# The order of work in the attention steps of a transformer layer: row maxima, token transposes and latents

**Profile.** One profiled execution on the slowest core, in us unless ns is written; L12 is line 12 of the kernel. 1 busy time (PEld: TensorE's weight loads), 2 busy tenths in 40 slices (PEclk: granted clock), 3 DMA queues, 4 the chain that ended last, 5 costly groups with the idle time before them and its releaser, 6 DMA issues.

```text
span 560.8 us, 7724 instructions
## 1 busy us (share of the span) xinstructions
PE 523.9 (93%) x2324; PEld 398.1 (71%) x2324; DVE 404.6 (72%) x1158; ACT 417.6 (74%) x729; POOL 132.3 (24%) x160
## 2 busy tenths in 40 slices
PE   5788998998998978999999999999999999999993
PEld 3456666666665656888887888888888888888782
DVE  3676687686686946867967967976977877876744
ACT  3276767767764558897897887887987988888862
POOL 5223542543543202011211201202202102112021
PEclk9999999999999979999999999999999999999997
DMA  6630000000000000000000000000000000000001
GB/s 189 234 97 2 2 1 0 1 2 0 1 1 1 0 3 2 0 0 20 19 0 19 3 15 19 0 19 19 0 19 19 0 19 19 0 19 19 0 20 38
DMA packets 19096, 11.75 MB, mean 21 GB/s; under 512 B 897, under 2 KB 17666, under 8 KB 19074
## 3 DMA queue, kind: packets, MB, share of 16 engines
q1 hardware_dynamic: 19074, 11.48, 6.8%
HBM read 7.28 MB, written 4.19 MB: 20 GB/s over the span
## 4 chain that ended last, share of the span: by engine, by line
PE 83%; DVE 7%; POOL 3%; ACT 3%; issue 2%; DMA 1%; POOLq 0%; SPq 0%
PE ps_h L1172 41%; PE ps_yt L1004 9%; PE ps_g L1172 5%; PE ps_y L1172 5%; PE ps_u L1172 5%; PE ps_prep L950 3%; PE ps_prep L1017 3%; PE ps_s L986 2%; PE ps_s L988 2%; PE ps_max L966 2%; POOL w_lo L362 2%; DVE row_max L684 1%; PE ps_max L972 1%; DVE max_junk L680 1%; PE ps_y L1222 1%
## 5 line engine op out<-in xcount | busy, mean ns | idle before, releaser
L1172 PE MATMUL ps_h<-h_hi,w_hi 128*128 128x512 f32 x512 | 204.5, 399 | 1.7 <-ACT h_full L542 1.1
L1172 PE MATMUL ps_h<-h_lo,w_hi 128*128 128x512 f32 x512 | 202.2, 395 | 0.0
L1172 PEld LDWEIGHTS ps_h<-h_hi,w_hi 128*128 128x128 f32 x512 | 96.2, 188 | 25.8 <-DVE h_lo L789 1.7
L1172 PEld LDWEIGHTS ps_h<-h_lo,w_hi 128*128 128x128 f32 x512 | 96.3, 188 | 22.0
L356 POOL TENSOR_TENSOR ln_rstd<-ln_var,minus_half 128x8 f32<-128x8 f32 (+1 forms) x19 | 27.9, 1468 | 246.8 <-DVE ln_var L250 246.8
L783 DVE SCALAR_TENSOR_TENSOR h_full<-ps_u,scales,gate 128x512 f32<-128x512 f32 x64 | 47.7, 748 | 48.8 <-ACT gate L531 48.7
L1004 PE MATMUL ps_yt<-probs,xa 128*128 128x512 f32 (+1 forms) x192 | 78.3, 504 | 2.9 <-POOL probs L345 2.8
L542 ACT ACTIVATE h_full<-ps_h,scales 128x512 f32<-128x512 f32 x64 | 44.1, 689 | 31.1 <-PE ps_h L1172 22.6
L435 ACT ACTIVATE probs<-ps_s 128x512 f32<-128x512 f32 (+1 forms) x96 | 45.5, 493 | 24.7 <-PE ps_s L988 23.7
L794 DVE TENSOR_TENSOR h_lo<-h_full,h_hi 128x512 fp32r<-128x512 f32 x64 | 44.0, 702 | 17.8 <-ACT h_hi L547 17.8
L799 DVE TENSOR_TENSOR h_lo<-h_full,h_hi 128x512 fp32r<-128x512 f32 x64 | 43.6, 685 | 16.8 <-ACT h_hi L558 16.8
(11 more groups left out here) (111 smaller groups left out, 936.7 us busy)
## 6 DMA issues: line engine op xcount, KB each, us to landing
out_dram<-x_sb SPq DMA_DIRECT2D x16, 256.0 KB, 2.3
x_sb<-x_dram SPq DMA_DIRECT2D x7, 512.0 KB, 3.7
w_raw<-w_mlp_t_dram SPq DMA_DIRECT2D x1, 2816.0 KB, 12.0
x_sb<-x_dram SPq DMA_DIRECT2D x2, 256.0 KB, 3.1
w_basis<-w_basis_dup_t_dram SPq DMA_DIRECT2D x1, 64.0 KB, 3.1
w_v_sb<-w_v_dram SPq DMA_DIRECT2D x1, 64.0 KB
w_o_sb<-w_o_t_dram SPq DMA_DIRECT2D x1, 64.0 KB
w_vx<-b_v_dram SPq DMA_DIRECT2D x1, 0.5 KB
```

The costliest lines, as they stand in the source:

```text
L1172: ins = pe.matmul(bank, w[:, chunk, cols], h[:, k, :], start=(k == 0 and n == 0), stop=(k == len(weights) - 1 and n == len(passes) - 1))
```

**Old kernel.**

| | before |
|---|---|
| median of 3 runs | 560.94 us (558.56 to 563.17) |
| the profiled execution: its own time / its span | 562.68 us / 560.8 us |
| granted clock, mean | 0.988 |
| PE busy | 523.9 us (93%) |
| VectorE (DVE) busy | 404.6 us (72%) |
| ScalarE (ACT) busy | 417.6 us (74%) |
| GpSimd (POOL) busy | 132.3 us (24%) |
| PE, DVE, ACT, POOL busy in 100 to 120 us | 19.14, 15.13, 14.64, 7.86 us |

**Computes.**

```python
# x: (8, 1024, 128) f32; R = 64 latents, 16 heads that share one score matrix
def attention(x, W_basis, W_v, b_v, W_o, b_o):
    latent = x @ W_basis.T                                   # (B, T, 64)
    v = x @ W_v.T + b_v
    scores = einsum('bqr,bkr->bqk', latent, latent) / sqrt(64)
    att = softmax(where(causal, scores, -inf))
    return (att @ v) @ W_o.T + b_o                           # the same att for every head
def ffn(x):                                                  # ternary weights, 128 -> 512
    h = silu((x @ w1.T) * s1) * ((x @ w2.T) * s2)
    h = gelu((h @ h1.T) * sh1); h = gelu((h @ h2.T) * sh2)
    return (h @ w3.T) * s3
x = x + layernorm(attention(layernorm(x)))
x = x + layernorm(ffn(layernorm(x)))
```

**Patch.** PE opens a step with both `latents` of the next batch, and ends it with `attend` 9, a transpose, `attend` 10 and 11, a transpose, and then the layout of the maxima. The other three engines' orders follow: ScalarE rounds the latents ahead of the first exponentials, and rounds weights at the end of the step; VectorE takes the statistics of batch b+3 at the end of the step in place of those of b+2 at its start; GpSimd copies the latents first, and does the weights and the power of batch b+3 last. Projections 2 and 3 of the batch before go to `ps_max`. The sign of the maximum moves into the row of ones. The bank arguments of `project` and `copy_o` become tensors; the same calls behind the steps are only rewritten.

```diff
@@ -367,28 +367,29 @@
             rstd1(1)
             for j in range(GT):
                 causal(0, j)
+            rstd1(2)
             for b in range(B):
+                if b + 1 < B:
+                    copy_hm(b + 1, 0)
                 if b > 0:
                     causal(b, 0)
                     causal(b, 1)
-                if b + 2 < B:
-                    rstd1(b + 2)
-                elif b + 2 == B:
-                    rstd_both(0)
-                if b > 0:
                     causal(b, 2)
                     causal(b, 3)
                 if b + 1 < B:
-                    copy_hm(b + 1, 0)
                     copy_hm(b + 1, 1)
                 if b > 0:
                     rstd_post(b - 1)
                 causal(b, 4)
-                for k in w_at[b]:
-                    lo_weights(k)
                 causal(b, 5)
                 causal(b, 6)
                 causal(b, 7)
+                for k in w_at[b]:
+                    lo_weights(k)
+                if b + 3 < B:
+                    rstd1(b + 3)
+                elif b + 3 == B:
+                    rstd_both(0)
 
 
             def add_y(g):
...
@@ -480,50 +482,56 @@
             copy_max_row(0, 1, ps_max)
             for b in range(B):
                 n = b + 1
+                if n < B:
+                    round_lat(n, 0)
                 if b > 0:
                     exp(b, 0)
+                if n < B:
+                    round_lat(n, 1)
+                if b > 0:
                     exp(b, 1)
-                    copy_o(b - 1, 2, 0)
-                    copy_o(b - 1, 3, 1)
+                    copy_o(b - 1, 2, ps_max[:, 0, :] if n < B else ps_prep[:, 0, :])
+                    copy_o(b - 1, 3, ps_max[:, 1, :] if n < B else ps_prep[:, 1, :])
                     exp(b, 2)
                     exp(b, 3)
-                if n < B:
-                    round_lat(n, 0)
+                if b + 2 < B:
+                    normalise(b + 2, range(0, 2), last=False)
                 exp(b, 4)
-                if n < B:
-                    round_lat(n, 1)
+                if b + 2 < B:
+                    normalise(b + 2, range(2, 4))
+                copy_yt(b, 0)
                 exp(b, 5)
-                copy_yt(b, 0)
-                if b == B - 1:
+                if n == B:
                     round_xt(0)
                 exp(b, 6)
                 if b + 2 < B:
-                    normalise(b + 2, half_tiles[0])
+                    normalise(b + 2, range(4, 6), last=False)
                 if n < B:
-                    copy_o(b, 0, 0)
-                    copy_o(b, 1, 1)
+                    copy_o(b, 0, ps_prep[:, 0, :])
                 exp(b, 7)
-                for k in w_at[b]:
-                    hi_weights(k)
+                if n < B:
+                    copy_o(b, 1, ps_prep[:, 1, :])
+                if b + 2 < B:
+                    normalise(b + 2, range(6, 8))
                 exp(b, 8)
-                if b + 2 < B:
-                    normalise(b + 2, half_tiles[1])
                 exp(b, 9)
                 if n == B:
-                    copy_o(b, 0, 1)
+                    copy_o(b, 0, ps_prep[:, 1, :])
                 exp(b, 10)
                 exp(b, 11)
-                if n == B:
-                    copy_o(b, 1, 1)
                 if b + 2 < B:
                     copy_xt(b + 2, 0)
+                if n == B:
+                    copy_o(b, 1, ps_prep[:, 1, :])
+                if n < B:
+                    copy_yt(b, 1)
+                if b + 2 < B:
+                    copy_xt(b + 2, 1)
                 if n < B:
                     copy_max_row(n, 0, ps_max)
                     copy_max_row(n, 1, ps_max)
-                if b + 2 < B:
-                    copy_xt(b + 2, 1)
-                if n < B:
-                    copy_yt(b, 1)
+                for k in w_at[b]:
+                    hi_weights(k)
 
 
             def silu(g, c):
...
@@ -724,31 +732,29 @@
             def prep_step(b):
 
                 n = b + 1
+                lo_lat(n, 0)
                 if b + 2 < B:
-                    ln1_stats(b + 2, 0)
-                    ln1_variance(b + 2, ln1_stats(b + 2, 1))
-                else:
+                    ln1_scale(b + 2)
+                if b > 0:
+                    last = post_stats(b - 1, range(2, NG))
+                lo_lat(n, 1)
+                take_max(n, 0, 1)
+                if b > 0:
+                    post_variance(b - 1, last)
+                take_max(n, 2, 3, 4, 5)
+                take_max(n, 6, 7, 8, 9, 10, 11)
+                join_max(n)
+                post_stats(b, range(0, 2))
+                if b > 0:
+                    add_x1(b - 1)
+                if b + 3 < B:
+                    ln1_stats(b + 3, 0)
+                    ln1_variance(b + 3, ln1_stats(b + 3, 1))
+                elif b + 3 == B:
 
                     v.wait_ge(x1_ready, 1)
                     x1_stats(0)
                     both_variance(0, x1_stats(1, at=GT))
-                if b > 0:
-                    last = post_stats(b - 1, range(2, NG))
-                lo_lat(n, 0)
-                if b > 0:
-                    post_variance(b - 1, last)
-                if b + 2 < B:
-                    ln1_scale(b + 2)
-                lo_lat(n, 1)
-                take_max(n, 0, 1, 2, 3, 4, 5, 6, 7)
-                post_stats(b, range(0, 1))
-                take_max(n, 8, 9)
-                post_stats(b, range(1, 2))
-                take_max(n, 10, 11)
-                join_max(n)
-                if b > 0:
-                    add_x1(b - 1)
-
 
             def x1_stats(g, at=0):
                 for t in range(GT):
@@ -881,6 +887,8 @@
             ln1_scale(1)
             take_max(0, 8, 9, 10, 11)
             join_max(0)
+            ln1_stats(2, 0)
+            ln1_variance(2, ln1_stats(2, 1))
             for b in range(B - 1):
                 prep_step(b)
...
@@ -945,8 +953,6 @@
 
             def latents(b, h):
                 pe.wait_ge(xt_ready, HALVES * b + h + 1)
-                if b >= 2:
-                    pe.wait_ge(o_ready, NG * (b - 2) + 3 + h)
                 pe.matmul(ps_prep[:, h, :], w_basis_x[:], xt[:, h * BANK:(h + 1) * BANK],
                           start=True, stop=True).then_inc(lat_done, 1)
 
@@ -961,8 +967,10 @@
                         pe.wait_ge(lo_ready, HALVES * b + h + 1)
                     if n >= 2:
                         pe.wait_ge(max_ready, NMX * b + n - 1)
-                    elif b > 0:
-                        pe.wait_ge(max_row_ready, HALVES * b)
+                    elif b == 1:
+                        pe.wait_ge(max_row_ready, HALVES)
+                    elif b > 1:
+                        pe.wait_ge(o_ready, NG * (b - 2) + 3 + n)
                     pe.matmul(ps_max[:, n % 2, 0:width], lat_hh[p][:, t * P:(t + 1) * P],
                               lat_hl[p][:, k:k + width], start=True, stop=True).then_inc(max_scores_done, 1)
...
@@ -1014,70 +1022,67 @@
                 pe.wait_ge(yt_copied, HALVES * b + h + 1)
                 for t in range(OT * i, OT * (i + 1)):
                     c = (t - OT * i) * (C + 1)
-                    ins = pe.matmul(ps_prep[:, bank, c:c + C + 1], yt_sb[:, t * P:(t + 1) * P], w_x[:],
+                    ins = pe.matmul(to_bank[:, c:c + C + 1], yt_sb[:, t * P:(t + 1) * P], w_x[:],
                                     start=True, stop=True)
                 ins.then_inc(o_done, 1)
 
             def step(b):
 
                 n = b + 1
+                latents(n, 0)
+                latents(n, 1)
                 if b > 0:
                     scores(b, 0)
                     scores(b, 1)
-                    pe.wait_ge(xt_ready, HALVES * n + 1)
-                    project(b - 1, 2, 0)
-                    pe.wait_ge(xt_ready, HALVES * n + 2)
-                    project(b - 1, 3, 1)
+                    project(b - 1, 2, ps_max[:, 0, :])
+                    pe.wait_ge(max_row_ready, HALVES * b + 2)
+                    project(b - 1, 3, ps_max[:, 1, :])
                     scores(b, 2)
                     scores(b, 3)
-                    latents(n, 0)
                     attend(b, 0)
-                    latents(n, 1)
+                    attend(b, 1)
                     scores(b, 4)
-                    attend(b, 1)
-                    scores(b, 5)
                     attend(b, 2)
                     attend(b, 3)
                 else:
-                    latents(n, 0)
-                    latents(n, 1)
                     scores(b, 4)
-                    scores(b, 5)
                 max_scores(n, 0, 1)
+                scores(b, 5)
+                max_scores(n, 2)
                 attend(b, 4)
+                max_scores(n, 3)
                 scores(b, 6)
-                max_scores(n, 2)
+                max_scores(n, 4)
                 attend(b, 5)
-                max_scores(n, 3)
-                project(b, 0, 0)
```

(66 more changed lines are left out.)

**Forecast.** PE was taken to bound the attention steps (19.14 of 20 us busy). Six boundaries at 1.5 us (9 us) plus 2 us for double weights made +11 us, of which 7 were taken: 568 us, range 560 to 575.

**Effect.** The edit cost 5.1% of the run time.

| | before | after |
|---|---|---|
| median (4 runs each) | 559.81 us (558.56 to 563.17) | 589.69 us (588.5 to 590.2) |
| ratio, 95% interval | | 1.0512 (1.0475 to 1.055) |
| the profiled execution: own time / span | 562.68 / 560.8 us | 589.76 / 587.8 us |
| granted clock, mean | 0.988 | 0.959 |

The change makes the kernel 5.1% slower. By the starts of the layout of the maxima, the 27.0 us between the two spans divide as in the next table. The profiled execution of the kernel before was one of its longer ones, so the spans differ by 27.0 us and the medians by 29.9.

A forecast was written before the change was run, and what follows sets the result against it.

The forecast's parts named there:

- The queue ahead of the mask: At each step's start, GpSimd's power and latents copy precede the first mask, so attending starts 7.5 us after the layout.
- steps behind the rounding of two weight blocks: In three steps, two weight remainders on GpSimd (2.52 us) push the power to +5.2 us, 0.7 us more.
- The price of the stall: PE's wait before the first attending product costs 2.4 us, less 0.9 gained: 1.5 us at each of six boundaries.
- the term of the waits: Step boundaries: six at 1.5 us make 9 us, plus 2 us for the double weights, +11 us in all.
- ScalarE's wait inside the other: Weights and latent roundings precede ScalarE's second exponential; the resulting stall lies inside the mask's stall, adding nothing.
- Of the 11 I take 7: Parts of the small gaps between PE's products may close, so only 7 of the 11 us loss were counted.
- a gain of 1.35: At the seventh boundary, without a power, the 1.35 us gain is eaten by the exposed maxima copy and the weights.
- The hole worth 6 to 7 us: PE's 0.86 us hole before the maxima layout, filled by two transposes and three attending products, saves 6 to 7 us.
- The strongest way to the other side: The mask isn't last, GpSimd being ready when PE comes, and the filled hole stays a gain: 555 us.

**Why the prediction was right in its direction and wrong in its size.**

It said 568 us (560 to 575), slower by over 1% at 0.56. It measured 589.69 against 559.81 us: 29.9 us more where 7 had been forecast.

The main cause of the outcome: in each attention step GpSimd masks the first chunk of probabilities too late, behind the power of a row variance, and PE works at half the clock when it starts again. With GpSimd's power moved behind the first two masks and nothing else changed, the kernel took 571.08 us, 18.6 us less than the 589.69 of the change. With the mask as late as in the change but PE kept working on useless products, it took 575.49 us, so 14.2 of the 29.9 us are the clock (16.4 by the increases over the kernel before in each round).

- **The queue ahead of the mask: right in its order, in part by luck in its length.** The prediction had the first attending product at 7.5 us behind the layout of the row maxima, from the residual add (2.19 us), the statistics (1.64), the power (1.64), the copy (1.04) and the mask. It came at 7.59 us behind the layout at 128.96 us, and the chain of waits runs through these. But that chain holds 0.6 us that the prediction didn't know, as one small VectorE operation took 0.78 us beside GpSimd's weight remainder and not 0.17; smaller terms that were set too high made up for it. In steps behind the rounding of two weight blocks, for which 8.2 had been forecast, it came at 8.05, 8.56 and 8.56.
- **The price of the stall: the step that failed.** The prediction charged the wait with its own length, 2.4 us, and left the clock out. In the trace the granted clock falls to 0.50 (1.2 GHz) between 1.5 us before and 1.0 us after PE starts again. Added up over slices of 1 us while PE works, what is missing from 1.00 is 1.6 to 1.7 us of work in five of the seven turns, and 2.7 and 3.0 us in the two with the longest waits (2.20 us). The six steps grew by 20.8 us; with the wait filled they grew by 8.9. So the term of the waits, 11 us by the sum, was about right, and the 11.9 us of the clock were missing.
- **ScalarE's wait inside the other: wrong.** The prediction had PE's wait for ScalarE lie within the one for GpSimd's mask. It lies ahead of it, 0.70 to 0.84 us in each of the six steps, at the scores of chunk 3, and the two together are 2.5 to 3.0 us of waiting. In the kernel with the power behind the masks it stays (4.7 us in seven), so it costs by itself.
- **"Of the 11 I take 7": too much struck off.** The sum of the waits was 11 us, and 4 were struck off for small gaps that would close. The six steps alone lost 8.9 us beside the clock, so at most 2 us closed, and other stretches took more. Step 0 added 2.1 us: PE waits 1.10 and 1.96 us there where it waited 0.61 and 1.12, and the clock falls as well. The stretch from the last layout on added 4.1 us, with a mask wait of 1.17 us and its low clock (1.7 us of work), where the prediction had let a gain of 1.35 and its costs cancel.
- **The hole worth 6 to 7 us: its place was right, what fills it was not.** PE's wait ahead of the layout did go. But it stays away too when the layout is put back ahead of the last two attending products and the second transpose: in a kernel with GpSimd's power and the rounding of the weights moved back near their old places, the time is 571.44 us that way and 572.26 with the late layout. So the moved products did not have to fill it. The earlier score products for the maxima, or VectorE's uninterrupted reductions, did; no run separates the two.
- **The strongest way to the other side** was that the mask isn't last and the kernel gets faster, to 555 us. Even with the power behind the first masks (571.08 us) it was 1.5% slower than before, so this way was closed.

On the clock, the Trainium skill, page "TensorE: Matmul & The Clock Gate", section "HAM oscillation — how this bites in real kernels", says that a wait which comes round in every turn of a loop lets PE fall back to half rate each time, so that the loss is paid per turn and not once. The trace agrees: the clock falls to 1.2 GHz at 62, 86, 110, 137, 161, 188 and 209 us, once for each step from 1 on.

What stays open: the 1.5 to 1.9% that is left when GpSimd's power stands behind the first masks. Its waits are named: between 45 and 205 us ScalarE 3.2 to 4.7 us, the maxima 4.0 to 4.5 us, masks 1.2 us, or 7.0 us with the weights back in the middle of the step; and step 0 is 3.1 to 5.7 us longer than before, with the clock at 0.50 for a part of it. But no run separates the orders of PE, VectorE and ScalarE.

**What to carry to other kernels.**

When a change moves products to another place, follow the slowest queue that feeds the first product after it: here a 0.9 us hole was traded for a chain of small operations on GpSimd. Price a new PE wait twice, once by its length and once by the granted clock behind it: 1.08 us alone cost little more than itself, 0.7 and 1.76 us with 0.44 us of work between cost 1.7 us of work on top. Whether the pair or the longer wait is what counts isn't shown. Filling such a wait with useless products is a quick way to tell idle time from clock, and putting the moved part back alone tells whether the gain was its own.

**What the runs showed of the hardware.**

**Where the clock falls.** In the kernel before with the power alone moved, five waits of 1.08 us left the clock at 1.00. In the change, 0.70 and 1.76 us close together were followed by 0.50 for 1.7 us of lost work; with 0.84 and 2.20 us, in two steps, the clock fell during the second wait and the loss was 2.7 and 3.0 us. The lengths of the waits alone don't decide it. The last step has waits of 0.40, 0.16 and then 1.17 or 1.18 us both in the changed kernel (first row) and in the one with the power behind the first masks (second row):

```profile
208.69 3.25 PE L1012 MATMUL ps_yt<-probs,xa 128*128 128x512 f32 x4 [1.17 <-POOL probs L345]
192.53 1.77 PE L1012 MATMUL ps_yt<-probs,xa 128*128 128x512 f32 x4 [1.18 <-POOL probs L345]
```

The clock fell to 0.50 behind the first and stayed at 1.00 behind the second. What made the difference isn't shown.

**Small VectorE operations wait for GpSimd.** The move of the weights to the end of the step put GpSimd's subtraction (the remainder of a rounded weight block) on top of VectorE's variance. The timeline of the changed kernel, 104 to 112 us:

```profile
105.41 2.53 POOL L362 TENSOR_TENSOR w_lo<-w_raw,w_hi 128x512 fp32r<-128x512 f32 x2 [4.02 <-ACT w_hi L459]
...
105.93 0.79 DVE L244 TENSOR_TENSOR ln_mean<-bn 128x8 f32<-128x8 f32 x1
106.64 0.16 DVE L245 TENSOR_TENSOR ln_t<-bn 128x8 f32<-128x8 f32 x1
...
106.83 1.13 DVE L246 TENSOR_SCALAR ln_mean<-ln_mean 128x8 f32<-128x8 f32 x1
...
107.88 0.16 DVE L247 SCALAR_TENSOR_TENSOR ln_var<-bn 128x8 f32<-128x8 f32 x1
```

Operations of 0.17 us took 0.79 and 1.13 us; the first ended at 106.72, beside the end of GpSimd's first block (half of 2.53 us: 106.68), the second at 107.96, beside the end of the second (107.94). In the kernel before both took 0.17 us. That is some 1.6 us on the chain to the mask, here and at 156 us. At 82, 132 and 183 us, beside a single block, only the first of the two is stretched, to 0.78 us, which is 0.6 us more; at 55 us, where the variance was done before the subtraction began, neither is. The Trainium skill, page "SBUF — State Buffer", section "SBUF: two separate sides", describes the port pair that the two engines share as an exclusive lock, held for a whole instruction; the ends in this trace agree.
